# The last load of a store-bound kernel, cut into sixteen transfers of 15 rows down to 1 and issued later

## What was changed

The load of tiles 14 and 15 becomes sixteen transfers, of 15, 14, 13, 12, 11, 10, 9, 8, 8, 7, 6, 5, 4, 3, 2 and 1 rows, 128 rows together. Each row is 16 KB, as before. They are issued when tile 10 has been computed, instead of tile 5. The third member of an entry of `LOADS` is now the tile after which the load is issued, `None` for the loads at the start; it is 0 and 3 for the two loads before, which is where they were. The waits for this load count 16 for each transfer.

```diff
-LOADS = ((0, 1), (1, 4), (4, 7), (7, 10), (10, 11), (11, 14), (14, 16))
+LOADS = ((0, 1, None), (1, 4, None), (4, 7, None), (7, 10, None), (10, 11, 0), (11, 14, 3), (14, 16, 10))
+
+LAST_LOAD_PARTS = (15, 14, 13, 12, 11, 10, 9, 8, 8, 7, 6, 5, 4, 3, 2, 1)
...
+    def parts_of(n):
+        return LAST_LOAD_PARTS if n == len(LOADS) - 1 else (P,)
+
+    def loaded(t):
+        return 16 * len(parts_of(load_of(t)))
...
             def load(n):
-                t0, t1 = LOADS[n]
-                at = slot_of(t0) * STRIDE
-                act.dma_start(even_odd[:, at:at + (t1 - t0) * STRIDE],
-                              x_tiles[:, t0 * STRIDE:t1 * STRIDE]).then_inc(x_loaded[n], 16)
+                t0, t1, _ = LOADS[n]
+                at, p0 = slot_of(t0) * STRIDE, 0
+                for parts in parts_of(n):
+                    act.dma_start(even_odd[p0:p0 + parts, at:at + (t1 - t0) * STRIDE],
+                                  x_tiles[p0:p0 + parts, t0 * STRIDE:t1 * STRIDE]).then_inc(x_loaded[n], 16)
+                    p0 += parts
...
-                act.wait_ge(x_loaded[load_of(t)], 16)
+                act.wait_ge(x_loaded[load_of(t)], loaded(t))
...
-                for n, (t0, t1) in enumerate(LOADS):
-                    if t0 >= SLOTS and t1 - 1 - SLOTS == t - DOUBLED:
+                for n, (_, _, after) in enumerate(LOADS):
+                    if after == t - DOUBLED:
...
-                        pool.wait_ge(x_loaded[load_of(t)], 16)
+                        pool.wait_ge(x_loaded[load_of(t)], loaded(t))
...
-                            pool.wait_ge(x_loaded[load_of(t + 1)], 16)
+                            pool.wait_ge(x_loaded[load_of(t + 1)], loaded(t + 1))
```

More of the change, by code:

```diff
@@ L67, in load_of @@
     def load_of(t):
-        return next(n for n, (t0, t1) in enumerate(LOADS) if t0 <= t < t1)
+        return next(n for n, (t0, t1, _) in enumerate(LOADS) if t0 <= t < t1)
+    def parts_of(n):
+        return LAST_LOAD_PARTS if n == len(LOADS) - 1 else (P,)
+    def loaded(t):
+        return 16 * len(parts_of(load_of(t)))
     def slot_of(t):
@@ L114, in double @@
                 nc.scalar.copy(twice[:, :, D - 1:W], even).then_inc(even_doubled, 1)
-            for n, (t0, _) in enumerate(LOADS):
-                if t0 < SLOTS:
+            for n, (_, _, after) in enumerate(LOADS):
+                if after is None:
                     load(n)
```

## What the kernel has to compute

```python
x = inputs.reshape(-1, F, D)                   # 2048, 32, 64
xt = jnp.transpose(x, (0, 2, 1))
had = jnp.einsum('bhd,bmd->bhmd', xt, xt)
had = had.reshape(B, F, D, D)                  # a reshape, not a transpose
iu, ju = jnp.triu_indices(D, k=1)
V = had[:, :, iu, ju]                          # 2016 pairs
return V.reshape(B, -1)                        # 2048 x 64512
```

## Baseline

| | before |
|---|---|
| time, median of 3 runs (lowest to highest) | 1271.33 us (1271.22 to 1271.92) |
| the profiled execution's time, and its span | 1270.88 us, 1269.0 us |
| DVE, POOL, ACT busy | 895.9, 731.3, 32.4 us |
| stores: transfers, MB written | 65, 528.5 |
| loads: transfers, MB read | 7, 16.8 |
| DMA rate over the span | 430 GB/s |

### Profiler output for the unedited kernel

How to read it: one execution, slowest core, us unless ns; L and a number is a source line. 1 busy time by engine, 2 the same in 40 slices (tenths; PEclk the granted TensorE clock), 3 DMA queues, 4 the chain that set the end, 5 groups by cost and what they waited for, 6 DMA issues and landing times.

```text
span 1269.0 us, 2462 instructions
## 1 busy us (share of the span) xinstructions
DVE 895.9 (71%) x1107; ACT 32.4 (3%) x34; POOL 731.3 (58%) x1110
## 2 busy tenths in 40 slices
DVE  5776866866577675776776776876866866866862
ACT  1000000000000000000000000000000000000000
POOL 5664655755466564665665664665665665655651
DMA  9999999999999999999999999999999999999998
GB/s 407 440 416 434 449 428 425 449 425 426 434 431 425 445 431 425 423 433 445 423 433 423 445 433 423 425 449 427 426 423 449 429 423 450 427 425 449 423 427 364
DMA packets 10387, 545.42 MB, mean 430 GB/s; under 512 B 1152, under 2 KB 1152, under 8 KB 1152
## 3 DMA queue, kind: packets, MB, share of 16 engines
q1 hardware_dynamic: 9360, 528.49, 96.4%
q10 hardware_dynamic: 1008, 16.78, 3.2%
HBM read 16.78 MB, written 528.48 MB: 430 GB/s over the span
## 4 chain that ended last, share of the span: by engine, by line
DMA 62%; DVE 36%; ACT 0%; issue 0%; DVEq 0%; ACTq 0%
DMA out_dram<-products 62%; DVE products L143 36%; DMA even_odd<-x_dram 0%; ACT even_twice L113 0%; ACT even_twice L114 0%; DVEq L77 0%; DVEq L152 0%; ACTq L125 0%
## 5 line engine op out<-in xcount | busy, mean ns | idle before, releaser
L143 DVE TENSOR_TENSOR products<-even_twice,even_odd 128x976 f32<-128x976 f32 (+18 forms) x1105 | 895.7, 887 | 347.7 <-DMA out_dram<-products 341.2
L168 POOL TENSOR_TENSOR products<-even_odd 128x112 f32<-128x112 f32 (+17 forms) x1105 | 731.0, 710 | 510.0 <-DMA out_dram<-products 505.4
L113 ACT COPY even_twice<-even_odd 128x992 f32<-128x992 f32 x16 | 15.8, 989 | 1058.4 <-DVE products L143 1051.9
L114 ACT COPY even_twice<-even_odd 128x1024 f32<-128x1024 f32 x16 | 16.1, 1009 | 0.0
L121 ACT ACT_TABLE_LOAD x1 | 1.3, 1283 | 2.7 <-issue 2.7
L146 DVE MEMSET even_twice<- 128x32 f32 x2 | 0.1, 85 | 0.8 <-PEq L214 0.8
L170 POOL MEMSET even_odd<- 128x8 f32 x1 | 0.1, 105 | 0.3 <-POOLq L214 0.3
L214 POOL MEMSET const-float32-0.0<- 128x1 f32 x1 | 0.1, 99 | 0.2 <-issue 0.2
L121 ACT COPY warm<-even_odd 128x8 f32<-128x8 f32 x1 | 0.2, 198 | 0.0
L214 POOL MEMSET const-bfloat16-1.0<- 128x1 bf16 x1 | 0.1, 102 | 0.0
L214 POOL MEMSET const-uint8-127<- 128x1 uint8 x1 | 0.1, 102 | 0.0
## 6 DMA issues: line engine op xcount, KB each, us to landing
out_dram<-products SPq DMA_DIRECT2D x63, 8064.0 KB, 24.1
even_odd<-x_dram ACTq DMA_DIRECT2D x4, 3072.0 KB, 27.8
out_dram<-products SPq DMA_DIRECT2D x1, 6048.0 KB, 25.1
even_odd<-x_dram ACTq DMA_DIRECT2D x2, 1024.0 KB, 15.3
even_odd<-x_dram ACTq DMA_DIRECT2D x1, 2048.0 KB, 29.5
out_dram<-products SPq DMA_DIRECT2D x1, 2016.0 KB, 16.4
```

What stands on the lines that cost most here:

```text
L113: nc.scalar.copy(twice[:, :, 0:D - 1], even[:, :, 1:D]).then_inc(even_doubled, 1)
L114: nc.scalar.copy(twice[:, :, D - 1:W], even).then_inc(even_doubled, 1)
L143: return nc.vector.tensor_tensor(place(buffer, k, i, m), first, second, MULT)
L168: return nc.gpsimd.tensor_tensor(place(buffer, k, i, m), first, second, MULT)
```

## A guess before measuring

The prediction took the stores to bound the kernel, with DMA engines busy 99.6% of their span. Nothing from the move and half of 2 to 3 us at the end, 1.5 us, gave 1269.8 us, range 1266.8 to 1273.2.

## On the chip

Run time stayed within half a per cent, up by 0.29%.

| | before | after |
|---|---|---|
| time, median of 11 runs each, taken together | 1271.22 us | 1274.91 us |
| ratio, 95% interval | | 1.0029 (1.0022 to 1.0036) |
| the profiled execution's time, and its span | 1270.88 us, 1269.0 us | 1274.49 us, 1272.7 us |
| DVE, POOL, ACT busy | 895.9, 731.3, 32.4 us | 895.8, 731.5, 32.4 us |
| DMA rate over the span | 430 GB/s | 428 GB/s |

The change costs 3.7 us, 0.3%. The engines compute as long as before, and the bytes are the same.

A forecast was written before the change was run, and what follows sets the result against it.

The forecast's parts named there:

- the stores bound the kernel: Where the change acts: store queue takes 96.4% of the DMA engines' span, load queue 3.2%; stores of 24.1 to 24.4 us.
- moving the load costs nothing by itself: Load issue moves from 474 us to about 860 us, over 100 us before tile 14 needs it; nothing expected from that.
- a transfer of n rows loads n engines: In the last load: n rows put one row on each of the n lowest engines; engine 0 gets 16, engine 15 none.
- The tilt's size: In the last load: 131 KB or about 4.9 us more for the lowest engine, 4.9 us less for the highest.
- The prize at the end: At the kernel's end, 1260 to 1269 us: levelled engines would save 2 to 3 us at most.
- Half of the prize: At the end: inexact fit and added completions on the low engines, so half is taken: 1.5 us gained.
- pays as far as the high engines end late: At the kernel's end: giving high engines fewer load bytes gains time to the extent they finish late; 1.5 us taken.
- The busy share of 99.6%: Over the DMA engines' span: store and load queues together keep the sixteen engines busy 99.6% of it.
- The strongest way to the other side: At the end: engines finish nearly together or lag out of number order; engine 0 ends last, about 1275.5 us; no separate chance.

## Looking back

### Why the prediction was wrong

It forecast 1269.8 us, 1.5 us faster, and gave "slower by over 0.2%" a chance of 0.21. Measured were 1274.91 us, 3.7 us slower, outside its range. The main cause: the cut load gives the lowest DMA engine 16 rows of 16 KB instead of 8, every store is complete only with its last engine, and the two buffers, each computed again only when its store has landed, let no engine run ahead by more than about 4 us at the loop's usual pace. So the load costs the loop what the most loaded engine needs, 9.3 us on the chain of stores instead of 5.8.

That it is the most loaded engine's share was shown by changing one thing at a time. Sent at the new place as one level transfer, the load left the time at 1271.82 us against 1271.57 us before. Cut the same way at the old place, it gave 1274.77 us. Cut into sixteen level transfers, with sixteen completions on every engine, it gave 1271.46 us. Sent to four engines only, it gave 1285.2 us, and at five stores running twelve engines were done within 1.0 us of each other and four were 5.2 to 10.0 us behind the first. The cost grows with the rows of the most loaded engine:

| rows on the most loaded engine | time less the kernel before | us a row beyond 8 |
|---|---|---|
| 8 (whole, late) | +0.3 us (ratio 0.9986 to 1.0006) | |
| 8 (sixteen level transfers) | -0.1 us (ratio 0.9992 to 1.0011) | |
| 12 (half of the tilt) | +2.0 us (ratio 1.0014 to 1.0032) | 0.51 |
| 16 (the change) | +3.7 us (ratio 1.0022 to 1.0036) | 0.46 |
| 32 (on four engines only, one run) | +13.6 us | 0.57 |

The intervals of 12 and 16 rows overlap, so the price of a row is rough; that the cost grows with the rows rests on the 13.6 us of 32. A row of 16 KB at the 26.9 GB/s of one engine (430 over sixteen, an estimate) takes 0.61 us, so most of each added row's time is in the total. What takes up the rest, 0.4 to 1.2 us in all by the medians, was not separated; a small lead of the loaded engines would do it.

Point by point:

- That the stores bound the kernel, and that moving the load costs nothing by itself, was right: the level load at the new place shows it.
- That a transfer of n rows loads n engines was right: the queue's packets show one completion for each row. The Trainium skill, in "DMA: Bandwidth & Descriptors", section "Why a DMA increments its semaphore by 16 and not by 1", says that such a transfer from this kind of queue runs on the lowest-numbered k engines and that the issuing engine writes the missing counts itself. The trace agrees on the number: the load's semaphore has 144 counts, 128 of rows and one more for each of the 16 transfers. That the engines are always the same ones is shown by the load on four engines, whose cost adds up to 32 rows and which leaves four engines behind at store after store; the trace doesn't give their numbers.
- The tilt's size, 4.9 us more for the lowest engine, was right as a term: 3.7 us of it came out as time. It was booked to the wrong place.
- The prize at the end was put at 2 to 3 us, from slices and short stretches less 2 us for the last store's completion. The size was about right, the working was not. By the counts, engines levelled at the last store would have ended about 3.2 us earlier (mean count 1265.37 us, last 1268.55). No row showed the 2 us: the last data packet ends at 1268.07 us and is counted at 1268.55. The engines that were 0.71 busy from 1260 to 1264 us were not done then; the first count comes at 1264.73 us.
- Half of the prize was taken off because the tilt would not fit and because small transfers add completions on the low engines. The completions cost nothing that the times show: sixteen on every engine, with level shares, gave 1271.46 us.
- The step that failed: the tilt "pays as far as the high engines end late", and half of the 2 to 3 us at the end was taken as gain. This treats the engines as sixteen queues that never stop, so that a head start at 860 us would still be there at 1265 us. So the 4.9 us on the lowest engine cost nothing in its sum unless that engine ended last. But the engines are coupled by every store, and the extra share was paid at once, as 3.7 us. In the kernel before, the spread between the first and the last engine at a store grows from 0.9 us at the third store to 3.4 us at the 23rd, then stays between 3.3 and 4.6 us and is 3.8 us at the last. After the change it grows to 9.9 us while the load runs and is 3.6 us again two stores later. At the last store it is 3.5 us: at most 0.3 us of the hoped-for gain was there. The same split sent at the old place left 3.8 us there.
- Why the spread stops near 4 us can be worked out. A buffer is computed again in 14.0 us once its store has landed. An engine that waits for work is done with a store 20.3 us after its issue, as the twelve spared engines were when the load went to four. So no engine is done with a store before 34.3 us after the landing of the store two ahead of it. Stores land every 19.0 us, which leaves 38.0 - 34.3 = 3.7 us ahead of the last engine, and more while a load makes them land more slowly. In the change, that limit was met: store 45 landed at 908.25 us, so store 47 could be done by 942.6, and its first count came at 942.61. Smaller differences last: in the kernel before, seven engines are 1.9 to 3.8 us behind at store 16 (346 us), and seven are still 1.3 to 4.1 us behind at store 33 (676 us).
- The busy share of 99.6%, from which the prediction started, does not show this. With the load on four engines, twelve engines finish early at every store and the mean share is still 0.92. A share near 1 does not say that no engine waits for another.
- The strongest way to the other side, that the lowest engine with its extra 4.9 us ends last, named 1275.5 us, close to the time (1271.3 and 4.9 would be 1276.2; what was taken off isn't said). It had the right term. But the cost was not paid at the end: it was paid at 857 to 929 us, and the end looks as it did. That the two come out so near is in part luck.

Which engines end late at the last store stays open, and so does whether sparing just those, by no more than the lead that the buffers allow, would be faster. The cause of the measured loss doesn't depend on it.

### What to carry to other kernels

When every transfer must be complete before its buffer is used again, the engine with the most bytes sets the pace at each of them; bytes taken off the other engines are worth nothing until that one has less. A lead given to some engines lasts only as far as the buffers let it: here what went beyond about 4 us was gone two stores after the load, while smaller differences lasted for many stores. Uneven work meant to level the end of a kernel would have to stay within that lead and fall on the engines that are ahead; no run here is known to have done that. Before paying for a tilt, read the completion times of single engines, not the mean busy share.

### What the runs showed of the hardware

The sixteen engines do not finish a level store together: in the kernel before, 13 of them count the last store within 0.2 us, and three are 1.7, 3.5 and 3.8 us later. That does not show slower engines, because their shares are not quite equal. A third queue, here of the kernel before, carries instructions over the same engines:

```profile
q14 instruction: 19, 0.16, 0.0%
```

It moves packets of 8 KB that take 0.31 us each, in groups of two or three, some 100 to 160 us apart. In all seven traces, whenever the spread grows by more than 0.25 us from one store to the next, packets of this queue or of a load started during that store or the one before; in the kernel before it grows by 0.8 us at store 32, 0.7 at 38, 1.0 at 45 and 0.5 at 53, where no load runs. Between them it mostly stays or falls, as from 4.3 us at store 45 to 3.3 at store 49. That these packets make the last engines late is likely, but no run took them away.

Beside the stream of large stores, the small loads of the change landed slowly. The load was issued from 856.7 to about 875 us and its last count came at 934.9 us, 78 us after the first issue, though the bytes of its most loaded engine are worth 9.8 us at 26.9 GB/s. It was still long before tile 14 was needed.
